# Edge counts ahead of the gathers, and dense units by a period, in a two-layer graph network kernel

### What does this kernel compute?

```python
def layer0(feat, rel_emb, edge_weight, src, dst, rel_type):
    msg = 0
    for r in range(8):
        msg = msg + where(rel_type == r, feat[src] @ rel_emb[r], 0)
    return segment_sum(msg * edge_weight[:, None], dst, NODES)

def layer1(x, src, dst, ...):
    att = sigmoid(x[src] @ W_att[:d] + x[dst] @ W_att[d:] + b_att)
    aggregated = segment_sum((x[src] @ W_msg + b_msg) * att, dst, NODES)
    # a GRU cell of aggregated and x, then a normalisation over the nodes
    ...
x = layernorm(x + layer0(x, ...))
x = layernorm(x + layer1(x, ...))
```

### What does the change do?

The two one-hot matrices and the counts no longer follow the turn of their group: `count_schedule` gives each group a place of its own, 9 slots after the one before it in turns below 50, 12 slots in turns below 100, then 14. Two tiles are counted per slot. The four copies follow 4 to 7 slots after the place, the store 9 slots after it, and the load of an item's counts follows the store of its panel's last group. The words that the selection and the one-hot matrices read are loaded separately. Dense units are placed at least 4 slots apart below turn 100, 3 below turn 140, then 2. One small vector step is added to the preparation (`row_of[:, 4:5]`), which moves some targets of the last triple away.

```diff
-UNIT_SLOTS = (0, 3, 5, 8, 11, 13)
+HOT_LEAD = 6
+COUNT_TILES = 2
+COPY_AT = TILES // COUNT_TILES
+STORE_AT = COPY_AT + 5
+
+def count_period(turn):
+    return 9 if turn < 50 else 12 if turn < 100 else 14
+
+def unit_period(turn):
+    return 4 if turn < 100 else 3 if turn < 140 else 2
+
+def count_schedule():
+    places, place = [], HOT_LEAD
+    for g in range(GROUPS):
+        places.append(place)
+        place += count_period(place // SLOTS)
+    return places
...
     while len(units) < BLOCKS * PANELS:
-        in_slot = place % SLOTS in UNIT_SLOTS if place < GROUPS * SLOTS else place % 2 == 0
+        in_slot = place >= begin_free
...
             units.append((place, item, item.first + len(units) - item.unit))
+            begin_free = place + unit_period(place // SLOTS)
...
+        for n, begin in enumerate(count_place):
+            for t in range(group_tiles(n)):
+                hot_at.setdefault(max(begin - HOT_LEAD + t, 0), []).append((n, t))
+                count_at.setdefault(begin + t // COUNT_TILES, []).append((n, t))
+            for c in range(BANKS):
+                copy_at[begin + COPY_AT + c] = (n, c)
+            store_at[begin + STORE_AT] = n
+            if n % 2 == 0 and n >= 2 and WORD_SLOTS <= n // 2 + 3 < PAIRS:
+                hot_words_at[begin - HOT_LEAD] = n // 2 + 3
         for item in items:
-            earliest = (item.panel * PANEL + panel_groups(item.panel) + 1) * SLOTS
+            earliest = count_place[item.panel * PANEL + panel_groups(item.panel) - 1] + STORE_AT + 1
...
-                        if s in (8, 10, 12, 14) and g < GROUPS:
-                            copy_counts(g, (s - 8) // 2)
+                        if g * SLOTS + s in copy_at:
+                            copy_counts(*copy_at[g * SLOTS + s])
...
-                        if s < TILES and g < GROUPS and s < group_tiles(g):
-                            count_tile(g, s)
+                        for of_group, t in count_at.get(g * SLOTS + s, []):
+                            count_tile(of_group, t)
...
-                        if n + 1 < GROUPS and TILES <= s < TILES + group_tiles(n + 1):
-                            if s == TILES:
-                                words_ready(n + 1)
-                            hot_tile(n + 1, s - TILES)
+                        for of_group, t in hot_at.get(n * SLOTS + s, []):
+                            hot_tile(of_group, t)
```

More of the change, by code:

```diff
@@ L37 @@
 HIGH_SLACK = 64
+LAST_COLS = TILE_START[LAST_TILES - 1] + TILE_WINDOW
 SELECT = RELS * TILE_WINDOW
@@ L155, in dense_schedule @@
 def dense_schedule(begin):
+    begin_free = begin
     messages_at = [(block_turn(b) + 1) * SLOTS + 7 for b in range(BLOCKS)]
@@ L227, in build @@
         index = sb("index", [P, GROUPS * TILES], I32)
-        words = sb("words", [P, WORD_SLOTS, WORDS, PAIR_TILES])
+        select_words = sb("select_words", [P, WORD_SLOTS, 2, PAIR_TILES])
+        hot_words = sb("hot_words", [P, WORD_SLOTS, 2, PAIR_TILES])
         xt_ring = sb("xt_ring", [P, RING * P])
@@ L286, in build @@
         steps_2 = sb("steps_2", [P, TRIPLES])
-        row_of = sb("row_of", [P, 4])
+        row_of = sb("row_of", [P, 5])
         case = sb("case", [P, 2])
@@ L348, in build @@
         consts_done = sem("consts_done")
-        words_here = [sem(f"words_here{s}") for s in range(WORD_SLOTS)]
+        select_words_here = [sem(f"select_words_here{s}") for s in range(WORD_SLOTS)]
+        hot_words_here = [sem(f"hot_words_here{s}") for s in range(WORD_SLOTS)]
         rows_here = [sem(f"rows_here{s}") for s in range(GATHER_SLOTS)]
@@ L447, in build @@
         load_at = {}
+        count_place = count_schedule()
+        hot_at, count_at, copy_at, store_at, hot_words_at = {}, {}, {}, {}, {}
+        for n, begin in enumerate(count_place):
[7 more added lines that the diff above has]
+                hot_words_at[begin - HOT_LEAD] = n // 2 + 3
         for item in items:
-            earliest = (item.panel * PANEL + panel_groups(item.panel) + 1) * SLOTS
+            earliest = count_place[item.panel * PANEL + panel_groups(item.panel) - 1] + STORE_AT + 1
             if item.index >= 3:
@@ L456, in build, with pair_words @@
         hits_before = [sum(len(block_triples(n)) for n in range(b)) for b in range(BLOCKS + 1)]
-        def pair_words(g):
+        def pair_words(g, ring, first):
             pair = g // 2
-            return edge_words[:, pair, :, :] if pair < WORD_SLOTS else words[:, pair % WORD_SLOTS, :, :]
+            return edge_words[:, pair, first:first + 2, :] if pair < WORD_SLOTS else ring[:, pair % WORD_SLOTS, :, :]
         def bank_width(c):
@@ L546, in windows_fit, with load_select_words, load_hot_words @@
                 sp.wait_ge(words_stored, 16 * WORD_STORES)
-                def load_words(pair):
+                def load_select_words(pair):
+                    first = pair * PAIR_WORDS
                     sp.wait_ge(select_made, (2 * pair - 6) * TILES)
-                    sp.dma_start(words[:, pair % WORD_SLOTS, :, :].rearrange("p w t -> p (w t)"),
-                                 edge_table[:, columns(pair, PAIR_WORDS)]).then_inc(words_here[pair % WORD_SLOTS], 16)
+                    sp.dma_start(select_words[:, pair % WORD_SLOTS, :, :].rearrange("p w t -> p (w t)"),
+                                 edge_table[:, first:first + PAIR_WORDS // 2])\
+                      .then_inc(select_words_here[pair % WORD_SLOTS], 16)
+                def load_hot_words(pair):
+                    first = pair * PAIR_WORDS + PAIR_WORDS // 2
+                    sp.wait_ge(hot_made, (2 * pair - 6) * TILES)
+                    sp.dma_start(hot_words[:, pair % WORD_SLOTS, :, :].rearrange("p w t -> p (w t)"),
+                                 edge_table[:, first:first + PAIR_WORDS // 2])\
+                      .then_inc(hot_words_here[pair % WORD_SLOTS], 16)
                 def load_x(b):
@@ L580, in windows_fit @@
                         if s == 0 and g % 2 == 0 and WORD_SLOTS <= g // 2 + 3 < PAIRS:
-                            load_words(g // 2 + 3)
+                            load_select_words(g // 2 + 3)
+                        if g * SLOTS + s in hot_words_at:
+                            load_hot_words(hot_words_at[g * SLOTS + s])
                         if s == 1 and g in TURN_BLOCK and TURN_BLOCK[g] + 2 < BLOCKS:
@@ L588, in windows_fit @@
                               .then_inc(x1_stored[b % RING], 16)
-                        if s == 15 and g < GROUPS:
-                            store_counts(g)
+                        if g * SLOTS + s in store_at:
+                            store_counts(store_at[g * SLOTS + s])
                         for item in load_at.get(g * SLOTS + s, []):
@@ L1242, in _ @@
                  v.tensor_sub(steps_2[:, :], triples[:, 2, :], triples[:, 1, :]),
+                 v.tensor_scalar(row_of[:, 4:5], row_of[:, 0:1], float(LAST_COLS), -16384.0, ALU.is_ge, ALU.mult),
                  v.tensor_add(row_of[:, 3:4], row_of[:, 1:2], row_of[:, 2:3]))
@@ L1248, in _ @@
             step(v.tensor_scalar(targets[:, :], targets[:, :], row_of[:, 3:4], None, ALU.add))
+            last_target = targets[:, TRIPLES - 1:TRIPLES]
+            step(v.tensor_add(last_target, last_target, row_of[:, 4:5]))
             dve.drain().then_inc(base_ready, 1)
@@ L1267, in windows_fit, with word @@
             def windows_fit():
[L1268 to L1273, removed]
+                def word(of_pair, n, w, t):
                     at = n % 2 * TILES + t
-                    return pair_words(n)[:, w, at:at + 1]
+                    return of_pair[:, w, at:at + 1]
                 def select_tile(n, t):
-                    tile = n * TILES + t
+                    tile, pair = n * TILES + t, n // 2
+                    of_pair = pair_words(n, select_words, 0)
+                    if tile % PAIR_TILES == 0 and pair >= WORD_SLOTS:
+                        dve.wait_ge(select_words_here[pair % WORD_SLOTS], 16 * (pair // WORD_SLOTS))
                     if tile >= SELECT_SLOTS:
                         dve.wait_ge(select_used, tile - SELECT_SLOTS + 1)
-                    v.tensor_scalar(select[:, tile % SELECT_SLOTS, :], iota[:, 0:SELECT], word(n, 1, t),
-                                    word(n, 0, t), ALU.is_equal, ALU.mult).then_inc(select_made, 1)
+                    v.tensor_scalar(select[:, tile % SELECT_SLOTS, :], iota[:, 0:SELECT], word(of_pair, n, 1, t),
+                                    word(of_pair, n, 0, t), ALU.is_equal, ALU.mult).then_inc(select_made, 1)
                 def hot_tile(n, t):
+                    pair = n // 2
+                    of_pair = pair_words(n, hot_words, 2)
+                    if n % 2 == 0 and t == 0 and pair >= WORD_SLOTS:
+                        dve.wait_ge(hot_words_here[pair % WORD_SLOTS], 16 * (pair // WORD_SLOTS))
                     if n > 0:
                         dve.wait_ge(hot_used, (n - 1) * TILES + t + 1)
```

(6 more changed lines are left out.)

### Where does the old version spend its time?

How to read it: one execution, slowest core, us unless ns; L and a number is a source line. 1 busy time by engine, 2 the same in 40 slices (tenths; PEclk the granted TensorE clock), 3 DMA queues, 4 the chain that set the end, 5 groups by cost and what they waited for, 6 DMA issues and landing times.

```text
span 2475.7 us, 41895 instructions
## 1 busy us (share of the span) xinstructions
PE 2021.6 (82%) x13511; PEld 1552.1 (63%) x13511; DVE 1970.5 (80%) x6582; ACT 1187.1 (48%) x2424; POOL 1641.6 (66%) x1621
## 2 busy tenths in 40 slices
PE   3766767667777778797698989899899898989996
PEld 3666666656666666666566666666666666655555
DVE  6866667667787878787698989989899898968766
ACT  2322323242434445454364655555555655668645
POOL 4777777777777777777777777777777777700000
PEclk9887888888988999899899999999999999999998
DMA  5433433434344445455355565555656556545401
GB/s 145 131 102 108 115 110 113 115 98 143 106 129 129 130 130 135 137 137 142 110 145 154 139 164 143 156 152 139 168 148 177 143 149 169 157 110 134 113 1 53
DMA packets 397222, 320.48 MB, mean 129 GB/s; under 512 B 233917, under 2 KB 344209, under 8 KB 396374
## 3 DMA queue, kind: packets, MB, share of 16 engines
q1 hardware_dynamic: 341526, 209.33, 29.8%
q0 software_dynamic: 51584, 105.75, 17.1%
q10 hardware_dynamic: 3892, 2.71, 0.5%
HBM read 214.17 MB, written 103.47 MB: 128 GB/s over the span
## 4 chain that ended last, share of the span: by engine, by line
POOL 33%; PE 27%; DVE 15%; issue 14%; ACT 7%; ACTq 3%; DMA 1%; POOLq 0%; DVEq 0%; SPq 0%
POOL space L669 33%; PE psum L1023 12%; PE psum L952 5%; DVE factors L1307 4%; DVE space L1287 4%; DVE space L1288 2%; DVE space L1281 2%; PE psum L967 2%; PE psum L981 2%; ACTq L761 2%; ACT factors L775 2%; DVE wide L1319 1%; PE psum L1127 1%; PE psum L1064 1%; ACT wide L763 1%
## 5 line engine op out<-in xcount | busy, mean ns | idle before, releaser
L669 POOL DMA_INDIRECT space<-in_x,index x1612 | 1640.1, 1017 | 520.5 <-issue 487.1
L1023 PE MATMUL psum<-factors,messages 128*128 128x481 f32 (+1 forms) x1568 | 762.4, 582 | 70.6 <-DVE factors L1307 68.7
L967 PEld LDWEIGHTS psum<-space 128*128 128x128 f32 x3224 | 492.9, 219 | 390.6 <-DMA space<-in_x,index 248.5
L952 PEld LDWEIGHTS psum<-space 128*128 128x128 f16 x6448 | 569.7, 105 | 224.5 <-issue 153.2
L967 PE MATMUL psum<-space 128*128 128x112 f32 x3224 | 519.6, 306 | 232.8 <-DMA space<-in_x,index 232.7
L952 PE MATMUL psum<-space 128*128 128x182 f16 (+1 forms) x6448 | 655.0, 255 | 38.3 <-ACT space L744 33.5
L1287 DVE TENSOR_SCALAR space<-key_iota,words 128x686 f16<-128x686 f16 x1548 | 630.7, 407 | 50.6 <-PE psum L952 50.1
L744 ACT ACTIVATE space<-psum 128x481 f16<-128x481 f32 (+1 forms) x808 | 415.3, 549 | 488.5 <-PE psum L952 488.5
L1307 DVE TENSOR_TENSOR factors<-factors,counts_in 128x481 f32<-128x481 f32 (+1 forms) x784 | 489.2, 635 | 164.5 <-ACT factors L775 163.4
L775 ACT ACTIVATE factors<-wide,messages 128x481 f32<-128x481 f32 (+1 forms) x784 | 511.9, 680 | 15.0 <-PE psum L1023 8.9
L1281 DVE TENSOR_SCALAR space<-iota,words 128x112 f32<-128x112 f32 x1548 | 477.2, 358 | 46.6 <-PE psum L967 42.7
(11 more groups left out here) (147 smaller groups left out, 923.5 us busy)
## 6 DMA issues: line engine op xcount, KB each, us to landing
count_table<-space SPq DMA_DIRECT2D x202, 453.2 KB
counts_in<-count_table SPq DMA_DIRECT2D x50, 841.8 KB
space<-in_x,index POOLq DMA_INDIRECT x1612
counts_in<-count_table SPq DMA_DIRECT2D x68, 360.8 KB
counts_in<-count_table SPq DMA_DIRECT2D x20, 481.0 KB
counts_in<-count_table SPq DMA_DIRECT2D x12, 601.2 KB
counts_in<-count_table SPq DMA_DIRECT2D x5, 721.5 KB
counts_in<-count_table SPq DMA_DIRECT2D x7, 453.2 KB
```

The source lines that it names most:

```text
L669: pool.indirect_dma_start(out=gathered[:, s, t, :], out_offset=None, in_=x, in_offset=bass.IndirectOffsetOnAxis(ap=index[:, tile:tile + 1] ...
L952: last = nc.tensor.matmul(to[:, 0:blocks, TILE_START[t]:TILE_START[t] + TILE_WINDOW], lo_hot[:, t, :], key_hot[:, t, keys].rearrange("p (h ...
L967: nc.tensor.matmul(to[:, :, TILE_START[t]:TILE_START[t] + TILE_WINDOW], gathered[:, s, t, :], select[:, n % SELECT_SLOTS, :].rearrange("p ...
L1023: nc.tensor.matmul(psum[:, UNIT_BANK + item.index % 2, 0:n], messages[:, b * MSG:b * MSG + FEAT], factors[:, u % FACTORS, 0:n], start=(b = ...
```

### How fast was the old version?

| what | before |
| --- | --- |
| time of the profiled execution | 2477.46 us |
| span of the profile | 2475.7 us |
| TensorE (PE) busy | 2021.6 us, 82% |
| VectorE (DVE) busy | 1970.5 us, 80% |
| ScalarE (ACT) busy | 1187.1 us, 48% |
| GpSimd (POOL) busy | 1641.6 us, 66% |
| gathers (L669), 1612 instructions | 1640.1 us busy, 1017 ns each; 520.5 us idle before them, 487.1 us of it "issue" |
| chain that ended last, by engine | POOL 33%, PE 27%, DVE 15%, issue 14%, ACT 7% |
| mean granted TensorE clock | 0.931 |

### What happened to the run time?

New time over old: 1.0109, so slower.

The changed kernel takes 2502.84 us (median of four runs, 2500.56 to 2505.17), against 2472.78 us for the kernel before in four runs. The ratio is 1.0109, with a 95% interval of 1.0083 to 1.0134: slower by about 1.1%. (The medians as they stand give 1.0122; the interval is of the ratio.) In the profiled executions the spans are 2475.7 us before and 2503.4 us after.

The account below looks back on a forecast made before the run. GpSimd's gathers were taken to set the pace until about 2164 us, followed by a tail of dense units and the final part. The sum was 2470 - 32 (tail) + 18 (stall) = 2456 us, range 2418 to 2505 us.

Parts of the forecast that it names:

- a shorter tail: After the gathers end: 19 us from 20 units fewer plus 13 us from TensorE keeping up, together 32 us gained.
- a stall of the gathers: First 50 turns: with waits on TensorE between, 0.3 to 0.5 us a turn lost, some 18 us.
- The gathers set the pace until about 2164 us: Before the tail: GpSimd issues gathers without a break, 1.34 us each late; a stalled gather is never made up.
- The part on units: In the tail: 20 units fewer, some 143 of 163 staying, at about 0.96 us each, give 19 us.
- TensorE's lag behind the gathers: Turns 140 to 202: without counts TensorE keeps up instead of ending some 20 us behind the gathers; 13 us gained.
- VectorE comes to the gathers' own pace below turn 50: Below turn 50: VectorE rises from 7.4 to 10.3 us a turn, the gathers' pace; from turn 50 on there is room.
- The strongest way to end slower: First 100 turns: VectorE and TensorE waiting for each other cost gathers 60 us, giving 2498 us; chance of slower 0.30.

### Why was the prediction wrong?

The prediction was 2456 us, faster; it was made of a shorter tail (minus 32 us) and a stall of the gathers (plus 18 us). The measured change is plus 27.7 us in the profiled spans, minus 38.1 us for the tail and plus 65.8 us for the gathers.

**The main cause.** The gathers of the source rows set the pace until they end, and many of them take longer while VectorE runs wide 16-bit one-hot matrices or products of two operands in SBUF. The change packs both more tightly: the mean gather went from 1017 to 1059 ns, 1612 of them from 1640.1 to 1707.0 us, and the last one ended at 2228.8 us instead of 2163.0. Of these 67 us, 34 were added to gathers with no product beside them and 33 to gathers with one (worked out from both traces, as time over 0.943 us a gather). Runs on the chip show the cause: with the products of the changed kernel narrowed from 481 to 37 columns, the gathers after turn 140 fell from 1.088 to 0.951 us each and the kernel took 2391.63 us; with the products put as an instruction of one input and the same duration (631 ns for 638), they fell to 0.948 us and the kernel took 2405.5 us; with the one-hot matrices narrowed, the first 400 gathers fell from 1.043 to 0.963 us and the kernel took 2432.21 us. The kernel before took 2479.59 us on the chip of the first and the third, 2468.47 us on that of the second. The first two of these left the early gathers long (1.038 and 1.034 us for the first 400), and the third left the late ones long (1.075 us): the one-hot matrices cost in the early turns and the products in the late ones. Between them both do: gathers 401 to 800 fell from 1.044 us to 1.002 with the products narrowed and to 0.985 with the one-hot matrices narrowed.

VectorE's work beside the gathers is nearly the same in both kernels (every one-hot matrix, and 648 products in place of 608), so it is mainly its order that costs. Before the change, each of the 608 products begun before the last gather's end had another VectorE instruction between it and the next product. After it there were 56 rows of two to five products without a gap, 47 of them after turn 140, where hardly any one-hot matrices are left to stand between. With the units' new periods alone, and the counts in their turns, there was no such row among 631 products; with the counts alone run ahead there were 56 rows, none longer than three. So the counts run ahead open the rows, and the denser units lengthen them.

**The gathers set the pace until about 2164 us, and what GpSimd loses is never made up.** This was right, and it made the loss whole: GpSimd issues one gather after another with 0.3 us between, before and after, and waits for buffers account for only 9.1 us after the change (4.0 us before).

**The tail is shortened by 32 us.** Right in kind, a little small: 38.1 us. The part on units was too low. I reckoned with 20 units fewer after turn 202 (143 in place of 163); the two schedules place 163 and 133 there, 30 fewer. By the clock, 138 in place of 177 units were begun after the last gather, 39 fewer, and part of that is only that the last gather came later. TensorE's lag behind the gathers fell as I had said: the last sum came 26.4 us after the last gather before (2189.4 us) and 10.2 us after it now (2239.0 us).

**VectorE comes to the gathers' own pace below turn 50, loses some 18 us there, and from turn 50 on there is room again.** This is the step that failed. I took the gather's duration as fixed, priced the loss at 18 us of stall in the first 50 turns, and put it at nothing from there on; VectorE's busy share was to tell it. Measured were 65.8 us, all in the duration of the gathers. The first 400 gathers did lose about 20 us, (1.043 - 0.994) x 400, but as longer gathers; that its size is near my 18 us is luck. There was no room after turn 50: the loss went on with 18 us up to number 800, 7 us up to 1120 and 22 us after turn 140, where I had expected VectorE and TensorE to have time to spare. They had (VectorE 141.4 of 250 us), but the units of an item come in bursts there. Of the late gathers 54 took over 1.4 us, one of them 3.07 us beside four products in a row; 36 did before, none of them over 1.7 us.

**The strongest way to end slower.** I gave it 60 us of stall and 2498 us, with two engines waiting for each other as the cause. The size is near the 65.8 us measured and the mechanism is another, so that is luck too. The signs stood in the trace before: its gathers took 0.966 us in the stage from 125 to 375 us (190.25 us for 197) and 1.041 us from 1875 to 2125 us (193.61 us for 186), though GpSimd's work was the same. Beside them VectorE was busy 162.1 us in the first stage and 226.8 us in the second.

**What the two halves do.** With the counts alone run ahead and the units at their old places, the kernel took 2506.21 us, where the kernel before took 2479.59 us on that chip: the last gather 44.8 us later, the tail 15.5 us shorter. With the units' new periods alone it took 2485.02 us, and its ratio of 1.0014 (0.9997 to 1.0032) is no difference: the last gather 21.1 us later, the tail 13.1 us shorter.

In the page "SBUF — State Buffer" of the Trainium skill, section "Who interferes with whom", VectorE and GpSimd are said to share one pair of ports, held by an exclusive lock: a VectorE instruction in a two-port mode takes it, and one with two inputs in SBUF contends with a GpSimd instruction that reads SBUF. The trace agrees for the product (638 ns with two inputs: late gathers at 1.088 us; 631 ns with one: 0.948 us). That the one-hot matrices run in a two-port mode is not shown by a run here; that they lengthen the gathers at full width is (1.043 us, and 0.963 us with 16 columns written). The other way round the trace shows no lock: products that began inside a gather took 0.65 us, like those that began between two gathers. The port itself shows in no record: "VectorE keeps the gather out" is measured, the lock is the explanation of the Trainium skill.

### What carries over to other kernels?

Where a GpSimd gather sets the pace, look at the spread of its own duration, not only at its waits: here 0.94 us was the free value, and the changed kernel's gathers with neither a product nor a one-hot matrix beside them took 0.947 us. Before moving VectorE work "into the gaps" beside such gathers, ask whether it is an instruction with two SBUF inputs or a wide 16-bit one, and whether it will come in bursts; a form with one input of the same length cost the gathers next to nothing (0.948 us for the late ones). An engine whose busy share falls can still slow its neighbour more, when its remaining work comes in rows without a gap. Harmless work left between two products may be worth something, since it lets a gather through; no run here tested that.

### What did the runs show of the hardware?

The gathers of the changed kernel (the first 40 left out), sorted by what VectorE ran beside them, that is, at any time between a gather's start and its end; worked out from the traces. "At 0.12 us" means that the instruction was running 0.12 us after the gather's start.

| on VectorE beside the gather | gathers | mean, us | longest, us |
| --- | --- | --- | --- |
| neither a product nor a one-hot matrix | 317 | 0.947 | 1.04 |
| one-hot matrices, no product | 634 | 1.029 | 1.53 |
| the same row, with one-hot matrices of 16 columns | 528 | 0.949 | 1.11 |
| a product at 0.12 us, no one-hot matrix | 147 | 1.419 | 3.20 |
| a product, but none at 0.12 us, no one-hot matrix | 165 | 0.953 | 1.61 |
| the row of 147, with the products of one input | 191 | 0.946 | 1.02 |

So a product does not hold up every gather beside it. It does when it runs about 0.12 us after the gather's start, and then the gather most often ends 0.81 or 0.82 us after the row of products does (117 of the 147). Where products began only 0.15 us or more after the gather's start, and no one-hot matrix ran beside it, the gather took 0.950 us (136 gathers, none over 1.02 us). What GpSimd does at that moment shows in no record. The kernel before has the same order: 1.084 us for its 127 gathers with a product at 0.12 us and no one-hot matrix, 0.952 us for 113 with a product at another time. The cost is thus one of phase as well as of amount: in the changed kernel fewer gathers had a product at 0.12 us (269 in place of 364, one-hot matrices beside them or not), but each paid more.

A gather between whose 0.10 and 0.94 us VectorE ran nothing took 0.943 us (217 gathers, none over 0.96 us). So no hidden wait for buffers, for TensorE or for transfers lengthens it. The selections (L1331), 32-bit instructions with one input, cost little: of the 317 gathers of the first row 14 took over 1.0 us. Whether it is the width or the 16-bit type that makes the one-hot matrices dearer is not tested.

The granted clock of TensorE was 0.84 from 1875 to 2125 us after the change, where TensorE was busy 184.9 us, and 0.98 before, where it was busy 230.5 us; in the stage from 375 to 625 us it was 0.96 after (209.8 us busy) and 0.87 before (175.9 us busy). It did not go by the busy time alone: with the products of one input it was 0.89 in the late stage at 220.0 us busy. What it costs is not told apart by any run here.
